# A fused two-layer transformer kernel on one core: the ReLU of one FFN quarter and the preparation of batches 5 to 7 are put in other slots

## The chip, the core and the metric

The kernel runs on one NeuronCore of one Trainium2 chip. The time is the device time of one execution in microseconds. Before the change it was 320.94 us (median of 3 runs, 319.62 to 321.09). Most executions of one kernel agree within 0.3%.

## The reference

Two pre-norm layers are computed on x of shape (8, 256, 128), float32, one after the other, for each of 8 batch items:

```python
x = x + L0_attn(layernorm(x))      # 16 heads of 8; RoPE; causal
x = x + L0_ffn(layernorm(x))       # relu(x @ W1 + b1) @ W2 + b2, inner size 512
x = x + L1_attn(layernorm(x))      # 16 heads of 8; with gain and biases; not causal
x = x + L1_ffn(layernorm(x))       # silu(gate) * up, integer weights, inner size 384
```

The attention of layer 0 softmaxes (q.k + 0.1 (q*q).(k*k)) / sqrt(8) twice, once with q and k and once with their halves rotated, and mixes the two results with a gate: 0.5 (o1 + o2) + 0.05 o1 o2 gate. Then comes the output weight Wo. The attention of layer 1 is a plain softmax attention without an output weight.

## The kernel before

**Phases and slots.** The attention is done in 16 phases of one batch item each: phases 0 to 7 are layer 0 of items 0 to 7, phases 8 to 15 are layer 1 of items 0 to 7. A phase has 16 slots, one for each head. Every engine runs its own copy of the same loop, `for i in range(-1, NPH + 2): for s in range(H)`, and in each slot it does what is due there. Engines meet by semaphores alone; each engine executes in the order in which its loop issues. Within a slot the items of the attention come first, and the steps of the tables below after them.

In slot s of phase i TensorE makes the scores of the next phase for the row maximum (L925 and L926 in layer 0, `scores(i + 1, s)`), then the shifted, transposed scores of this phase (L952, L954 or L956, `shifted(i, s)`). VectorE takes the row maxima (L752, L754), ScalarE exponentiates the shifted scores (L590, `exp`) into a ring of 8 buffers PB, and in layer 0 GpSimd sets the part above the diagonal to zero for two slots at once in each odd slot (`cut`, L466 and L469). TensorE multiplies the probabilities with the values (`pv`, L978) in four groups: in slots 6, 10 and 14 and, for the last, in slot 2 of the next phase. The group of slot 6 needs the cuts of slots 1 and 3, that of slot 10 the cuts of slots 5 and 7, that of slot 14 the cuts of slots 9 and 11. The shifted scores of slot s need the exp of slot s - 2, the scores of slot s need the maximum of slot s - 3.

**What else is due in a slot.** Three hand-written tables place the rest. `STEP` gives, for each layer, the (phases later, slot) of each step that follows an item's attention. For layer 0 item b these are: transposes of the attention output (`oT0`, L987), normalisation (`norm_o`, L764 and L766), the gate product on GpSimd (`zg`, L488), its use on VectorE (`z`, L797), transposes (`zT`, L994), the product with Wo (`wo`, L1000), the addition to x with the statistics of the next norm (`add_wo`), the norm on GpSimd (`norm1`), transposes (`xT1`), the first FFN. The first FFN makes its hidden layer in four quarters. TensorE makes quarters 0 and 1 into one PSUM bank in slot 1 (`h0`, L1008), ScalarE takes them out with ReLU and bias into HR (`relu0`, `relu1`, L604), then TensorE makes quarters 2 and 3 into the same bank in slot 5 (`h1`, L1008) and ScalarE takes them out in slots 6 and 7. `h1` waits until `relu1` has emptied the bank. The products with W2 (L1021) are due in slots 7 and 8. All this is done for item b two phases after its attention, thus in phases 2 to 9.

**Preparation of items 3 to 7.** Items 0 to 2 are prepared ahead of the loop. `STAGE_A` gives the slots for items 3 to 7, counted from the start of phase 0, so that 42 is slot 10 of phase 2. Its steps are: `bn`, the statistics on VectorE (L685, L689); `norm`, on GpSimd (L420, L421, L423 and two of L430, into XN); `xT`, the transposes on TensorE (L875), and in the same slot their copy to XT on ScalarE (L547); `q`, `k`, `v`, the projections (L889, L895); `rot_q`, `rot_k`, the rotation on GpSimd (L439), with the products on VectorE (L711) ahead of it in the slots of `q` and `k`; `sq_q`, `sq_k`, squares on ScalarE (L552); `hi`, two casts to 16 bit on ScalarE (L564); `lo`, two subtractions for the rest on VectorE (L716), which are then stored to DRAM by SyncE's queue (`store0`), from which the stacked operands of the scores are loaded. In ScalarE's loop a slot's exp comes first, then the copy of the attention output (slot 11), then the ReLUs, then the table `STAGE_A`.

SyncE's list divides each phase in two: `store0` of an item comes early in the phase if the slot of `lo` modulo 16 is under 4, and late otherwise.

Of the kernel before, what the change touches and what calls it, by code (L numbers as in the profile page):

```python
# [40 lines left out]


STEP = ({"oT0": (1, 4), "norm_o": (1, 5), "zg": (1, 6), "z": (1, 7), "zT": (1, 9), "wo": (1, 10), "add_wo": (1, 11),
# [30 lines left out]

STAGE_A = {3: dict(bn=None, norm=None, xT=-8, q=-6, k=-5, v=-3, rot_q=-4, rot_k=-3, sq_q=-4, sq_k=-2, hi=-1, lo=1),
           4: dict(bn=-2, norm=0, xT=3, q=5, k=6, v=7, rot_q=7, rot_k=8, sq_q=8, sq_k=10, hi=12, lo=14),
           5: dict(bn=2, norm=4, xT=13, q=15, k=17, v=18, rot_q=18, rot_k=20, sq_q=19, sq_k=21, hi=22, lo=24),
           6: dict(bn=12, norm=15, xT=26, q=28, k=29, v=30, rot_q=30, rot_k=32, sq_q=31, sq_k=33, hi=40, lo=42),
           7: dict(bn=31, norm=35, xT=42, q=44, k=45, v=46, rot_q=46, rot_k=52, sq_q=47, sq_k=53, hi=55, lo=57)}
A_BANK = {3: (6, 6, 7, 6), 4: (6, 6, 7, 6), 5: (6, 7, 6, 7), 6: (6, 6, 7, 6), 7: (6, 6, 7, 6)}  # L80


# [1104 lines left out]
```

## Time and profile before

| | us |
|---|---|
| median of 3 runs | 320.94 |
| profiled execution, its own time | 320.94 |
| its span | 319.0 |
| TensorE, matmuls | 292.7 (92%) |
| VectorE | 252.6 (79%) |
| ScalarE | 217.0 (68%) |
| GpSimd | 176.8 (55%) |
| mean granted clock of TensorE, as a share of full speed | 0.973 |

The span is the time from the first to the last instruction in the profile. Matmuls are pipelined, so a busy TensorE is not TensorE at its peak. A row of the timeline gives start, length, engine, line of the kernel, operation, what it writes and reads, the shapes, and how many instructions are merged in it; a bracket at its end tells how long the engine had been idle before and which instruction ended that. PE is TensorE (PEld its weight loads), DVE VectorE, ACT ScalarE, POOL GpSimd, SP SyncE. Times in a row are us from the start of the span. A phase i begins here with the exp of its slot 0: 33.10 (phase 0), 50.15, 67.84, 86.31, 103.98, 121.20, 138.42, 155.70, 173.54 (phase 8), 192.12.

### The profile page before, as it was taken

How to read it: one execution, taken by the hardware profiler on the slowest of the kernel's cores; microseconds unless marked ns; L12 is line 12 of the kernel's file. 1: busy time of each engine (PE TensorE's matmuls, PEld its weight loads, DVE VectorE, ACT ScalarE, POOL GpSimd, SP SyncE). 2: the span in 40 equal slices, each digit the busy share in tenths (PEclk: the TensorE clock that was granted, in tenths of full speed). 3: DMA queues.
4: the chain of work that ended last, by engine and by line, in shares of the span. 5: the costliest groups of instructions: out<-in, count | busy, mean ns of one | idle time of the engine just before them, and what ended most of it. 6: DMA issues, size and time to landing. Idle time of an engine off the chain costs nothing.

```text
span 319.0 us, 8438 instructions
## 1 busy us (share of the span) xinstructions
PE 292.7 (92%) x2852; PEld 209.1 (66%) x2852; DVE 252.6 (79%) x1000; ACT 217.0 (68%) x494; POOL 176.8 (55%) x406
## 2 busy tenths in 40 slices
PE   6769799899999999999999999999999999999945
PEld 4545566677776777777687766776666565655634
DVE  7878988987969877676777776779798989895464
ACT  7661566776676868685867767787778767677621
POOL 5642767778695868687777523527272717170210
PEclk9976799999999999999999999999999999999997
DMA  6977224411313121211212010021312111100001
GB/s 194 340 167 167 66 55 116 117 51 52 108 46 94 44 83 53 85 51 40 73 37 70 22 43 27 25 60 28 77 26 62 42 44 27 44 3 19 17 1 33
DMA packets 23178, 21.59 MB, mean 68 GB/s; under 512 B 2944, under 2 KB 20096, under 8 KB 23136
## 3 DMA queue, kind: packets, MB, share of 16 engines
q1 hardware_dynamic: 23136, 21.05, 23.9%
q8 instruction: 23, 0.38, 0.5%
q14 instruction: 19, 0.16, 0.2%
HBM read 13.18 MB, written 7.34 MB: 64 GB/s over the span
## 4 chain that ended last, share of the span: by engine, by line
PE 51%; DVE 25%; POOL 13%; issue 6%; ACT 4%; POOLq 0%; ACTq 0%; DVEq 0%
PE bank L978 11%; DVE NM L757 7%; PE bank L952 5%; PE bank L1008 4%; PE bank L1021 4%; PE bank L928 4%; POOL XN L430 3%; PE bank L929 3%; POOL RS L423 3%; POOL PB L469 3%; PE bank L956 3%; DVE JUNK L754 3%; PE bank L1067 2%; PE bank L1053 2%; PE bank L875 2%
## 5 line engine op out<-in xcount | busy, mean ns | idle before, releaser
L590 ACT ACTIVATE PB<-bank 128x384 f32<-128x384 f32 (+1 forms) x256 | 134.6, 545 | 47.7 <-PE bank L954 23.9
L757 DVE TENSOR_REDUCE NM<-bank 128x2 f32<-128x512 f32 x128 | 83.8, 684 | 21.0 <-PE bank L929 20.6
L952 PE MATMUL bank<-QS,KS 128*128 128x256 f16 x256 | 70.2, 275 | 2.4 <-ACT PB L590 1.6
L978 PE MATMUL bank<-PB,VP 128*32 128x256 f32 (+1 forms) x1024 | 61.7, 358 | 1.0 <-ACT PB L590 0.9
L754 DVE CUSTOM_DVE_ANT_0 JUNK<-bank,MSF 128x256 bf16<-128x256 f32 x128 | 53.7, 419 | 0.0
L752 DVE CUSTOM_DVE_ANT_0 JUNK<-bank,MSF 128x128 bf16<-128x128 f32 x128 | 36.3, 284 | 17.6 <-PE bank L926 17.5
L978 PEld LDWEIGHTS bank<-PB,VP 128*32 128x32 f32 x1024 | 26.7, 109 | 24.0 <-issue 9.5
L469 POOL TENSOR_SCALAR_AFFINE_SELECT PB<-PB 128x512 f32<-128x512 f32 x64 | 41.8, 654 | 0.0
L926 PE MATMUL bank<-KS,QS 96*128 96x256 f16 x128 | 35.8, 283 | 0.0
L928 PE MATMUL bank<-KS,QS 96*128 96x256 f16 x128 | 35.2, 275 | 0.4
L929 PE MATMUL bank<-KS,QS 96*128 96x256 f16 x128 | 34.6, 271 | 0.0
L956 PE MATMUL bank<-QS,KS 128*128 128x256 f16 x128 | 34.4, 271 | 0.0
L925 PE MATMUL bank<-KS,QS 96*128 96x128 f16 x128 | 29.1, 228 | 4.0 <-DMA KS<-scr 2.0
L952 PEld LDWEIGHTS bank<-QS,KS 128*128 128x128 f16 x256 | 24.7, 96 | 11.9 <-ACT PB L590 9.1
L466 POOL TENSOR_TENSOR HELD<-EPSC 128x1 f32<-128x1 f32 x64 | 13.4, 209 | 30.0 <-ACT PB L590 29.9
L954 PE MATMUL bank<-QS,KS 128*128 128x128 f16 x128 | 28.0, 219 | 0.0
L420 POOL TENSOR_TENSOR VE<-MV,EPSC 128x2 f32<-128x2 f32 x32 | 6.7, 208 | 37.5 <-DVE MV L689 37.5
L430 POOL TENSOR_SCALAR XN<-xs,NMN,RS 128x128 f32<-128x128 f32 x54 | 24.6, 465 | 2.8
L458 POOL CAST HGL<-HG 128x256 f16<-128x256 f32 x15 | 6.0, 398 | 32.6 <-DVE HG L786 32.6
L423 POOL TENSOR_TENSOR RS<-VE,EPSC 128x2 f32<-128x2 f32 x32 | 22.6, 706 | 2.5
L875 PE MATMUL bank<-IDF,XN 128*128 128x128 f32 x64 | 13.4, 292 | 8.5 <-DVE XN L696 2.9
L889 PE MATMUL bank<-XT,W 128*128 128x256 f32 x64 | 19.8, 448 | 0.9 <-ACT XT L547 0.6
(101 smaller groups left out, 604.3 us busy)
## 6 DMA issues: line engine op xcount, KB each, us to landing
scr<-PR SPq DMA_DIRECT2D x16, 256.0 KB, 2.7
QS<-scr SPq DMA_DIRECT2D x16, 128.0 KB, 2.7
QS<-scr SPq DMA_DIRECT2D x32, 64.0 KB, 2.8
KS<-scr SPq DMA_DIRECT2D x32, 64.0 KB, 2.8
KS<-scr SPq DMA_DIRECT2D x16, 128.0 KB, 2.9
scr<-PR SPq DMA_DIRECT2D x16, 128.0 KB, 1.9
out_x<-xs SPq DMA_DIRECT2D x8, 128.0 KB, 1.9
W<-in_w SPq DMA_DIRECT2D x1, 576.0 KB, 5.9
```

The source lines that it names most:

```text
L430: ins = pool.tensor_scalar(XN[n][p][:, t], xs[:, b * TPB + t], NMN[:, n, p, t:t + 1], RS[:, n, p, t:t + 1], ALU.add, ALU.mult)
L469: pool.affine_select(out=pr, in_=pr, compare_op=ALU.is_ge, fill=0.0, base=0, pattern=[[0, 4], [1, P]], channel_multiplier=-1).then_inc(s_c ...
L590: act.activation(PB[:, s % RING, 0:n], scored(i, s)[:, 0:n], ACT.Exp).then_inc(s_e, 1)
L752: dve.tensor_tensor_reduce(JUNK[:, g % 3, 0], o[:, 0:P], MSF[:, 1], -1.0, 3e38, ALU.add, ALU.min, accum_out=m[:, s, 0:1])
L754: dve.tensor_tensor_reduce(JUNK[:, g % 3, 1:3], o[:, P:3 * P].rearrange("q (n k) -> q n k", n=2), MSF[:, :], -1.0, 3e38, ALU.add, ALU.min, ...
L757: dve.tensor_reduce(m[:, s, 0:2], o[:, :].rearrange("q (n k) -> q n k", n=2), AX.X, ALU.max, negate=True).then_inc(s_mx, 1)
L926: ins = pe.matmul(o[:, P:3 * P], q[:, P:2 * P], k[:, :], start=True, stop=True)
L928: pe.matmul(o[:, 0:S], q[:, 0:P], k[:, :], start=True, stop=True)
L929: ins = pe.matmul(o[:, S:2 * S], q[:, P:2 * P], k[:, :], start=True, stop=True)
L952: pe.matmul(o[:, 0:S], k[:, 0:P], q[:, :], start=True, stop=True)
L956: ins = pe.matmul(o[:, S:2 * S], k[:, P:2 * P], q[:, :], start=True, stop=True)
L978: ins = pe.matmul(o, v, pr, start=(g % 2 == 0 and kt == 0), stop=True, skip_group_check=True)
```

## The change

Two tables have other numbers in them; no instruction is added or taken away.

```diff
-"relu1": (2, 3)
+"relu1": (2, 4)
...
-           5: dict(bn=2, norm=4, xT=13, q=15, k=17, v=18, rot_q=18, rot_k=20, sq_q=19, sq_k=21, hi=22, lo=24),
-           6: dict(bn=12, norm=15, xT=26, q=28, k=29, v=30, rot_q=30, rot_k=32, sq_q=31, sq_k=33, hi=40, lo=42),
-           7: dict(bn=31, norm=35, xT=42, q=44, k=45, v=46, rot_q=46, rot_k=52, sq_q=47, sq_k=53, hi=55, lo=57)}
+           5: dict(bn=6, norm=10, xT=13, q=15, k=17, v=18, rot_q=18, rot_k=20, sq_q=19, sq_k=21, hi=22, lo=24),
+           6: dict(bn=18, norm=22, xT=27, q=28, k=29, v=30, rot_q=30, rot_k=32, sq_q=31, sq_k=33, hi=35, lo=37),
+           7: dict(bn=34, norm=39, xT=43, q=44, k=45, v=46, rot_q=46, rot_k=52, sq_q=47, sq_k=53, hi=55, lo=57)}
```

The first edit holds for every item: `relu1` is done one slot later. For item 5 `bn` and `norm` are later (slots 6 and 10 of phase 0). For item 6 `bn` goes to slot 2 of phase 1, `norm` to slot 6 of phase 1, `xT` to slot 11 of phase 1, while `hi` and `lo` are earlier, in slots 3 and 5 of phase 2. For item 7 `bn`, `norm` and `xT` go to slots 2, 7 and 11 of phase 2.

## Rows read from the trace of the kernel before

**Rows 1.** The page, section 1, and one row of section 5 (idle time before, last).

```profile
PE 292.7 (92%) x2852; PEld 209.1 (66%) x2852; DVE 252.6 (79%) x1000; ACT 217.0 (68%) x494; POOL 176.8 (55%) x406
...
L685 DVE BATCH_NORM_STATS2 STAT<-xs 128x6 f32<-128x128 f32 x64 | 15.3, 282 | 0.4
```

**Rows 2.** Busy time by stretch (start:end, length, busy), phases 2 and 5.

```profile
67.84:86.31 18.47, 17.47 (x181) 13.32 (x178) 15.54 (x89) 12.83 (x33) 13.44 (x33) 1.00 0.26 77
...
121.20:138.42 17.22, 16.64 (x180) 12.87 (x180) 12.69 (x82) 12.50 (x32) 12.94 (x33) 1.00 0.22 65
```

**Rows 3.** The chain of waits, in order of time: start, length, what; phase 5.

```profile
125.81 1.03 PE bank L1008 x4
...
132.52 0.64 PE bank L1000 x4
```

**Rows 4.** Timeline of phase 5, slots 3 to 5 (start, length, engine, line).

```profile
124.73 0.49 ACT L590 ACTIVATE PB<-bank 128x384 f32<-128x384 f32 x1
...
125.12 0.47 ACT L604 ACTIVATE HR<-bank,SM 128x256 f32<-128x256 f32 x1
...
124.81 0.22 PE L954 MATMUL bank<-QS,KS 128*128 128x128 f16 x1
...
125.70 0.30 PEld L1008 LDWEIGHTS bank<-XT,W 128*128 128x128 f32 x2
```

**Rows 5.** Timeline of phase 8, slots 3 to 5.

```profile
177.28 0.60 ACT L590 ACTIVATE PB<-bank 128x512 f32<-128x512 f32 x1
...
177.78 0.47 ACT L604 ACTIVATE HR<-bank,SM 128x256 f32<-128x256 f32 x1
...
178.36 0.73 PEld L1008 LDWEIGHTS bank<-XT,W 128*128 128x128 f32 x4
```

**Rows 6.** Timeline of phase 0: GpSimd, then TensorE.

```profile
37.85 0.19 POOL L420 TENSOR_TENSOR VE<-MV,EPSC 128x2 f32<-128x2 f32 x1
...
39.05 0.88 POOL L430 TENSOR_SCALAR XN<-xs,NMN,RS 128x128 f32<-128x128 f32 x2
...
45.42 0.64 POOL L469 TENSOR_SCALAR_AFFINE_SELECT PB<-PB 128x512 f32<-128x512 f32 x1
...
46.53 0.39 PE L875 MATMUL bank<-IDF,XN 128*128 128x128 f32 x2
...
47.26 0.86 PE L978 MATMUL bank<-PB,VP 128*32 128x256 f32 x16
```

**Rows 7.** Timeline of phase 1, slots 6 to 10.

```profile
57.22 0.73 POOL L488 TENSOR_TENSOR ZG<-Y,SM 128x256 f32<-128x256 f32 x1
...
58.88 1.74 DVE L716 TENSOR_TENSOR PR<-QR,PR 128x512 f16<-128x512 f32 x2
...
58.98 1.09 POOL L469 TENSOR_SCALAR_AFFINE_SELECT PB<-PB 128x512 f32<-128x512 f32 x1
...
60.13 0.86 PE L978 MATMUL bank<-PB,VP 128*32 128x256 f32 x16 [0.19 <-POOL PB L469]
```

**Rows 8.** Timeline of phase 1, slots 11 and 12.

```profile
62.40 1.10 PE L889 MATMUL bank<-XT,W 128*128 128x256 f32 x4
...
62.60 0.37 ACT L598 COPY OT<-bank 128x256 f32<-128x256 f32 x1
```

**Rows 9.** Timeline of phase 2, slot 8, then TensorE's waits in 60:87 (us, times, longest).

```profile
76.10 1.13 ACT L564 CAST PR<-QR 128x512 f16<-128x512 f32 x2
...
PE bank L994 <- DVE Z L797: 0.5, 1, 0.5
...
PE bank L935 <- DVE NM L754: 0.4, 1, 0.4
...
PE bank L875 <- DVE TQ L711: 0.2, 1, 0.2
```

**Rows 10.** Busy time by stretch, before and in TensorE's lower clock (PEclk).

```profile
32.00:34.00 2.00, 0.56 (x5) 0.38 (x6) 1.96 (x18) 1.58 (x4) 0.58 (x3) 1.00 0.00 0
...
36.00:38.00 2.00, 1.99 (x11) 1.61 (x12) 1.96 (x13) 0.96 (x3) 2.00 (x6) 0.50 0.59 181
```

2 rows, old and new, of the table STEP are left out of this document.

## The prediction

> **What bounds the kernel now.** I read the page first: TensorE is busy for 92% of the span, VectorE for 79%, GpSimd for 55% [rows 1]. Next the busy time by phase. A phase that carries only the steady work lasts 17.22 us, with TensorE busy for 16.64 of them; phase 2, which also prepares items 6 and 7, lasts 18.47 [rows 2]. Then the chain inside a steady phase: the second half of the first FFN's input product (h1, L1008) lies on it at 125.81, and from there it runs in TensorE's own order to the Wo product at 132.52 [rows 3]. So in phases 2 to 9, where all edited steps but the first few lie, a late instruction of TensorE is a later end, unless it eats a wait that stands there already. Last I read the timeline around each edit. "Slot" is the step of the common loop, and each engine takes its steps in slot order.
>
> **relu1, one slot later (eight times, phases 2 to 9).** Nothing is removed or added; ScalarE runs exp of slot 4 ahead of relu1 and not behind it. But h1 writes the bank that relu1 empties, and TensorE issues it in slot 5. Now: exp of slot 3 at 124.73, relu1 at 125.12 for 0.47, so done at 125.59; TensorE starts h1's first weights at 125.70, without idling [rows 4]. The cover is thus 0.11. Afterwards exp of slot 4, whose scores are complete at 124.81 + 0.22 = 125.03, starts at 125.12; relu1 follows after an exp's issue distance, 125.12 - 124.73 = 0.39, at 125.51, and ends at 125.98. h1 starts there, 0.3 late. Behind the waiting h1 on TensorE are the scores of slots 6 and 7, the PV products and everything to Wo, so it is lost [rows 3]. The earlier exp of slot 4 buys nothing: its user (the shifted scores of slot 6) stands behind h1. Phases 3 to 7: 5 x 0.3 = 1.5. In phases 8 and 9 an exp covers 512 columns and holds the next one back 177.78 - 177.28 = 0.50; relu1 then ends at 177.78 + 0.50 + 0.47 = 178.75 against h1's start at 178.36, 0.4 to 0.45 [rows 5]. Two such: 0.9.
>
> **Item 5: statistics slot 2 to 6, norm slot 4 to 10 (phase 0).** The norm is a GpSimd sequence from 37.85 to 39.05 + 0.88 = 39.93, 2.08 long [rows 6]. The transposes that read it stay in slot 13, at 46.53, so it had 6.6 us to spare. In its new place it follows the cut of slot 9, which ends at 45.42 + 0.64 = 46.06: done at 48.14, and the transposes start 1.6 late. Behind it on GpSimd waits the cut of slot 11 (0.14 for the small add ahead of it, and 0.64): 48.92. The PV group of slot 14, at 47.26, needs that cut: again 1.66 late, so both cost the same time once. I take 1.7; below, if exps that now hold TensorE up in these slots hide part, 1.0; above, 2.1. The upper end is this: next to VectorE's subtraction L716 a cut took 1.09 and not 0.64 [rows 7], and the subtractions of item 4 are due in slot 14.
> The Trainium skill (SBUF — State Buffer, "Who interferes with whom") says that a VectorE instruction with two inputs in SBUF shuts out a GpSimd instruction that reads SBUF for its whole length. The 1.09 agrees. By the rule the displaced cut would always pay the 0.45 and the sum would be 6.7; by the undisturbed rows it is 6.3, and the end 2.1 already covers it.
> The statistics cost VectorE 2 x 0.28 and two short aggregates [rows 1]; in slot 6 they put off maxima whose users trail by two slots. Between 0 and 0.6, and what they cost falls ahead of the wait for the norm, which swallows it: 0.
>
> **Item 6: statistics 12 to 18, norm 15 to 22, transposes 26 to 27, high cast 40 to 35, low 42 to 37.** The norm lands in slot 6 of phase 1, behind the gate product that ends at 57.22 + 0.73 = 57.95 [rows 7]. It ends at 60.03 in place of idle time, but the cut of slot 7, now at 58.98, comes after it: 60.03 + 0.14 + 0.64 = 60.81, and the PV group of slot 10, now at 60.13, needs it: 0.7, up to 1.2 with the subtractions of rows 7 beside it. I take 0.8. What the norm leaves (GpSimd at the start of phase 1) gives nothing: the cut there frees early, but its PV group is in slot 6.
> The transposes in slot 11 have their copy on ScalarE behind exp and the OT copy of slot 11. The OT copy starts at 62.60; 0.25 to 0.37 later the XT copy can start, and it takes 0.37, so it ends at 63.0. The projection in slot 12, now at 62.40, starts then: 0.6 [rows 8]. Bounds 0.2 and 0.8.
> The high casts go from slot 8 to slot 3 of phase 2, between exp 3 and exp 4. Two take 1.13 [rows 9], about 1.0 until the next can start. With relu1 behind exp 4 they stand in its way as well: h1 of phase 2 is 0.3 + 1.0 = 1.3 late. In their old slot 8 nothing of TensorE waited for them. The low subtraction moves with them and leaves VectorE before the Wo addition. The store of the result keeps its place in SyncE's list (slots 10 and 5 are both past the point where the list divides), and no DMA is moved.
>
> **Item 7: statistics 31 to 34, norm 35 to 39, transposes 42 to 43.** The norm no longer stands ahead of the gate product of phase 2. Three waits of TensorE there can go: 0.5 for Z, 0.4 for the maxima, 0.2 ahead of a transpose [rows 9], together -1.1, at best; if they stay, 0. With TensorE 1.3 late from slot 5 they go almost surely. The transposes cost 0.6, as for item 6. Phase 2: 1.3 + 0.6 - 1.1 = 0.8.
>
> **Sum.** 1.7 (phase 0) + 0.8 + 0.6 (phase 1) + 0.8 (phase 2) + 1.5 (3 to 7) + 0.9 (8 and 9) = 6.3. The profiled execution took 320.94 (span 319.0 and 1.94 around it), and that is the median also. Predicted: 327.2.
>
> **Rivals.**
> (a) Only relu1 costs. The moved norms and transposes come just in time, the high casts are paid for by the three waits. For it: GpSimd is busy only 55% of the span [rows 1]. Against it: the 1.6 in phase 0 is an instruction order with no slack in it. 1.5 + 0.9 = 2.4, and about 0.3 in phase 2: 323.6.
> (b) The 1.6 us in which TensorE waits in phase 0 lower its clock. For it: the granted clock was 1.00 in 32:34 and 0.50 in 36:38, the lower of its two levels, 1.2 GHz, after TensorE had been busy for 0.56 of the 2 us from 32 [rows 10]. Against it: there it idled for 1.44 of 2 us, here one wait of 1.6 stands between full slots. 36:38 alone, all at the lower level, does in 2 us what would take about 1; if two such stretches follow the wait, up to 2 us are lost, and I take 1.4 of it as an estimate between one and two: 328.6.
> The Trainium skill (TensorE: Matmul & The Clock Gate, "Part 1: The HAM clock gate") ties the lower level to an idle engine. Here the row shows that it fell although TensorE had worked in between (0.56 of the 2 us), so the trace is stricter than the rule; by the rule (b) would not happen and 327.2 would stand.
> (c) Faster. The place is the crossing of phases 1 and 2. Phase 2 lasts 18.47 and a steady one 17.22: an excess of 1.25. If this excess is made by norms and casts that run too early (GpSimd's norm ahead of the gate product, VectorE's low subtraction ahead of the Wo addition) and phases 0 and 1 hold something like it, the new slots give 1.25 + 0.5 + 0.5 back. That decides once h1 really has more than the 0.11 of slack that I read, as it would if exp 4 did not come first: 320.94 - 2.2 = 318.7. Against it: the starts read above.
> (d) No effect: moved steps are covered and TensorE's 0.3 waits vanish in others: 320.9.
>
> **Chances.** Forecast 0.58, (a) 0.15, (b) 0.15, (c) 0.07, (d) 0.05. A measurement of this kernel tells about 0.5% (1.6 us) from no change. Slower by more is the forecast with (a) and (b): 0.88; faster 0.07; same 0.05. The range goes from just under (a), 323.2, to the upper ends of the forecast and (b), 327.2 + 0.4 + 0.4 + 1.4 = 329.4, say 329.6.
>
> **What would show it.** In each of phases 3 to 9 exp 3, exp 4, relu1 in this order, and TensorE idle for about 0.3 ahead of h1, ended by ScalarE's HR. In phase 2 about 1.3 there, unless the casts found room. In phase 0 a wait of about 1.6 ahead of the transposes of slot 13, ended by GpSimd's XN. In slot 12 of phases 1 and 2 a wait ended by the XT copy. Steady phases of 17.5 in place of 17.22. I am wrong if h1 does not idle, or if phases 0 to 2 end no later than now.

## The result: 2.9% slower, and more than forecast

The changed kernel takes 330.49 us in the median (328.73 to 331.34, 4 runs), against 321.01 for the kernel before on the same chip (4 runs). The ratio is 1.0291, with a 95% interval of 1.0250 to 1.0333. Forecast were 327.2 us and a range of 323.2 to 329.6. The direction was right; the size was too small, and the range missed the time by 0.9 us. The cost in us of an experiment below is worked out from its measured ratio, so it can differ by some tenths from the difference of the two medians.

The profiled execution of the changed kernel took 328.89 us with a span of 326.9, so it is one of the shorter ones. Its page, sections 1 and 4 (rows of before: [rows 1]):

```profile
PE 292.8 (90%) x2852; PEld 208.5 (64%) x2852; DVE 252.1 (77%) x1000; ACT 216.8 (66%) x494; POOL 176.5 (54%) x406
...
PE 55%; DVE 22%; POOL 9%; issue 7%; ACT 6%; POOLq 0%; ACTq 0%; DVEq 0%
```

Every engine does the same number of instructions in the same busy time as before, within 0.5 us. The 7.9 us more of span are waits alone.

The length of each phase in us, from the exp of its slot 0 to that of the next, read from the timelines of several kernels (the experiments are described below):

| phase | before | changed | relu1 alone | all moves but relu1 | item 6 norm alone | transposes alone |
|---|---|---|---|---|---|---|
| start of phase 0 | 33.10 | 33.96 | 33.94 | 34.81 | 34.10 | 33.74 |
| 0 | 17.05 | 17.37 | 16.01 | 17.37 | 16.00 | 16.00 |
| 1 | 17.69 | 19.96 | 17.68 | 19.96 | 20.69 | 18.46 |
| 2 | 18.47 | 19.73 | 18.04 | 18.54 | 18.47 | 18.97 |
| 3 | 17.67 | 17.45 | 17.73 | 17.46 | 17.67 | 17.45 |
| 4, 5, each | 17.22 | 17.60 | 17.60 | 17.22 | 17.22 | 17.22 |
| 6 | 17.27 | 17.65 | 17.66 | 17.27 | 17.28 | 17.27 |
| 7 | 17.84 | 18.23 | 18.24 | 17.85 | 17.85 | 17.84 |
| 8 | 18.58 | 19.06 | 19.07 | 18.58 | 18.58 | 18.58 |
| 9 | 18.46 | 18.95 | 18.95 | 18.46 | 18.46 | 18.46 |
| 10 to 14 | 78.88 | 78.88 | 78.85 | 78.86 | 78.86 | 78.88 |
| 15 and end | 29.53 | 30.49 | 29.47 | 30.50 | 29.79 | 30.26 |

The phases repeat from kernel to kernel within 0.03 us wherever the instruction order and TensorE's clock are the same, so that a difference of 0.4 us can be read from single profiles. Three entries differ for another reason, which is the clock: the start (33.1 to 34.8), phase 0 of the kernel before, which holds a spell of the lower clock (without it 16.00 or 16.01), and the end. Against 16.00 for phase 0 the changed kernel is 1.37 longer there, 2.27 in phase 1, 1.26 in phase 2, 0.22 shorter in phase 3, 1.54 longer in phases 4 to 7 and 0.97 in phases 8 and 9: 7.2 us. The prediction had 6.3 for the same sum. (Start and phase 0 together end at 51.33 in place of 50.15, which is 1.18 and makes it 7.0 as one adds it up from the two profiles.)

The end is 0.96 longer in the profiled execution. Busy time by stretch at the end of the changed kernel (start:end, length, TensorE's busy time, its weight loads, VectorE, ScalarE, GpSimd, then PEclk, DMA share, GB/s):

```profile
315.90:317.90 2.00, 0.57 (x2) 0.20 (x2) 0.94 (x3) 0.00 (x0) 0.70 (x1) 0.90 0.00 0
317.90:319.90 2.00, 1.09 (x6) 0.78 (x7) 0.42 (x1) 0.39 (x2) 0.00 (x0) 0.50 0.23 66
319.90:321.90 2.00, 2.00 (x11) 1.47 (x10) 1.53 (x4) 1.06 (x3) 0.00 (x0) 0.50 0.00 0
321.90:323.90 2.00, 2.00 (x11) 2.00 (x10) 0.94 (x3) 0.07 (x1) 0.00 (x0) 0.50 0.00 0
```

The same work in the kernel before:

```profile
312.00:314.00 2.00, 2.00 (x12) 1.32 (x11) 1.18 (x4) 0.82 (x3) 0.00 (x0) 0.57 0.01 3
314.00:316.00 2.00, 2.00 (x12) 2.00 (x12) 1.21 (x3) 0.34 (x1) 0.00 (x0) 0.58 0.00 0
```

The last products of these kernels run at the lower clock, after stretches in which TensorE had little to do (busy 0.57 of 2 us from 315.9). In the kernel before the clock has 0.57 and 0.58 there and is back at 1.00 for the last stretch. Here it is 0.50 throughout. The kernel with relu1 alone has 0.56 and 0.59 and an end of 29.47; the one with all moves but relu1 has 0.50 and an end of 30.50. The kernel with the transposes alone has an end of 30.26 and the one with item 6's norm alone one of 29.79. Nothing ties this to one of the edits.

### relu1: the wait ahead of h1

A steady phase again, slots 3 to 5, timeline of ScalarE and TensorE in the changed kernel (rows of before: [rows 4]):

```profile
129.60 0.87 ACT L590 ACTIVATE PB<-bank 128x384 f32<-128x384 f32 x2
130.36 0.48 ACT L604 ACTIVATE HR<-bank,SM 128x256 f32<-128x256 f32 x1
...
130.46 0.22 PE L954 MATMUL bank<-QS,KS 128*128 128x128 f16 x1
...
130.95 0.73 PEld L1008 LDWEIGHTS bank<-XT,W 128*128 128x128 f32 x4 [0.50 <-ACT HR L604]
130.98 1.10 PE L1008 MATMUL bank<-XT,W 128*128 128x256 f32 x4 [0.30 <-ACT HR L604]
```

The two exps are now merged in one row and relu1 stands behind them, as foreseen. h1's first matmul comes 130.98 - 129.60 = 1.38 after exp 3. Before it came 125.73 - 124.73 = 1.00 after:

```profile
125.73 1.10 PE L1008 MATMUL bank<-XT,W 128*128 128x256 f32 x4
```

The chain of the changed kernel shows what lies between:

```profile
129.62 0.32 issue
...
129.99 0.48 ACT PB L590
130.47 0.37 ACT HR L604
130.84 0.14 issue
130.98 1.10 PE bank L1008 x4
```

relu1 ends at 130.84, its first weights follow at 130.95 and the matmul at 130.98, 0.11 and 0.14 later. In the kernel before, relu1 ended at 125.12 + 0.47 = 125.59 and the same two followed at 125.70 and 125.73: again 0.11 and 0.14. The 0.11 to the weights is the same in all of phases 2 to 9 of both kernels. So h1 already started as soon as relu1 let it before the change, and the 0.11 that the prediction read as cover was none. The profile shows no idle time there, but a slight delay: h1's matmul started 0.14 after the one ahead of it (L954 at 125.59), while L987, which also follows an L954 (124.81), started 0.06 after it (124.87). relu1 ends 1.24 after exp 3 in place of 0.86, and the whole 0.38 reaches h1: 0.38 a phase, not 0.3, and 0.48 to 0.49 in phases 8 and 9. Over the whole kernel TensorE's waits list the new one eight times:

```profile
PE bank L1008 <- ACT HR L604: 3.6, 8, 1.3
PE bank L889 <- ACT XT L547: 1.9, 3, 0.7
PE bank L978 <- POOL PB L469: 1.7, 1, 1.7
```

(The number before the first comma is the sum in us, then the times, then the longest.) The 1.3 is that of phase 2, the second line has the two late projections with 0.65 each, and the third is the PV group that the next part is about.

### Item 5 and item 6: the norms

Phase 0, slots 9 to 14, GpSimd and TensorE in the changed kernel (rows of before: [rows 6]):

```profile
45.24 0.64 POOL L469 TENSOR_SCALAR_AFFINE_SELECT PB<-PB 128x512 f32<-128x512 f32 x1
45.84 0.20 POOL L420 TENSOR_TENSOR VE<-MV,EPSC 128x2 f32<-128x2 f32 x1
45.99 0.20 POOL L421 TENSOR_TENSOR NMN<-MV,EPSC 128x2 f32<-128x2 f32 x1
...
47.07 0.87 POOL L430 TENSOR_SCALAR XN<-xs,NMN,RS 128x128 f32<-128x128 f32 x2
...
48.05 0.64 POOL L469 TENSOR_SCALAR_AFFINE_SELECT PB<-PB 128x512 f32<-128x512 f32 x1
...
48.00 0.44 PE L875 MATMUL bank<-IDF,XN 128*128 128x128 f32 x2 [1.48 <-POOL XN L430]
```

The norm is 2.1 long (45.84 to 47.94) and TensorE waits 1.48 for it. The subtractions L716 that were expected beside it did not run then: VectorE's maximum waited for the same TensorE. The transposes come 48.00 - 33.96 = 14.04 after the start of the phase; in the kernel with relu1 alone, whose phase 0 is that of before at full clock, they come 12.38 after. They are thus 1.66 late, and so is the PV group of slot 14 (1.67). But the phase is only 1.37 longer, since 0.3 come back behind it, where TensorE otherwise waits for exps and copies; 1.7 was forecast. The statistics in slot 6 are not free either: TensorE waits 0.58 for the maxima at 43.66, which it does in every kernel that has this move and in no other. What part of the 1.66 this makes was not taken apart.

Phase 1, slots 6 to 10, in the changed kernel (rows of before: [rows 7]):

```profile
59.23 0.41 POOL L421 TENSOR_TENSOR NMN<-MV,EPSC 128x2 f32<-128x2 f32 x1
59.72 0.71 POOL L423 TENSOR_TENSOR RS<-VE,EPSC 128x2 f32<-128x2 f32 x1
60.53 1.48 POOL L430 TENSOR_SCALAR XN<-xs,NMN,RS 128x128 f32<-128x128 f32 x2
61.98 0.19 POOL L466 TENSOR_TENSOR HELD<-EPSC 128x1 f32<-128x1 f32 x1
62.12 0.63 POOL L469 TENSOR_SCALAR_AFFINE_SELECT PB<-PB 128x512 f32<-128x512 f32 x1
...
59.16 0.43 DVE L797 SCALAR_TENSOR_TENSOR Z<-ZG,Y 128x256 f32<-128x256 f32 x1
...
60.06 1.29 DVE L716 TENSOR_TENSOR PR<-QR,PR 128x512 f16<-128x512 f32 x2
...
62.81 0.86 PE L978 MATMUL bank<-PB,VP 128*32 128x256 f32 x16 [1.69 <-POOL PB L469]
```

In the kernel before, VectorE's Z and its subtractions stand in just this place:

```profile
57.98 0.43 DVE L797 SCALAR_TENSOR_TENSOR Z<-ZG,Y 128x256 f32<-128x256 f32 x1
```

In the changed kernel the norm is 2.9 long (59.09 to 61.98). Its XN pair takes 1.48 beside the subtractions and 0.87 in phase 0; its NMN takes 0.41 beside Z and 0.20 alone. The cut of slot 7 and the PV group of slot 10 follow, 1.69 of waiting where there were 0.19.

### The profile page after: what moved, and what is told of

Its sections match the earlier page's. It is cut to its first block, busy times and chain, and to the rows that moved or that the text cites. A ratio compares the mean times of both kernels' runs of the same rounds, so it can differ in the third digit from the quotient of the medians.

```text
span 326.9 us, 8438 instructions
## 1 busy us (share of the span) xinstructions
PE 292.8 (90%) x2852; PEld 208.5 (64%) x2852; DVE 252.1 (77%) x1000; ACT 216.8 (66%) x494; POOL 176.5 (54%) x406
## 4 chain that ended last, share of the span: by engine, by line
PE 55%; DVE 22%; POOL 9%; issue 7%; ACT 6%; POOLq 0%; ACTq 0%; DVEq 0%
PE bank L978 12%; DVE NM L757 7%; PE bank L1008 5%; PE bank L952 5%; PE bank L1021 5%; PE bank L928 3%; PE bank L929 3%; POOL XN L430 2%; PE bank L1067 2%; PE bank L956 2%; PE bank L926 2%; PE bank L889 2%; PE bank L1053 2%; ACT PB L590 2%; PE bank L875 2%
## 5 line engine op out<-in xcount | busy, mean ns | idle before, releaser
L978 PE MATMUL bank<-PB,VP 128*32 128x256 f32 (+1 forms) x1024 | 61.7, 358 | 2.5 <-POOL PB L469 1.7
L978 PEld LDWEIGHTS bank<-PB,VP 128*32 128x32 f32 x1024 | 26.7, 109 | 25.6 <-issue 9.3
L469 POOL TENSOR_SCALAR_AFFINE_SELECT PB<-PB 128x512 f32<-128x512 f32 x64 | 41.1, 643 | 0.0
L954 PE MATMUL bank<-QS,KS 128*128 128x128 f16 x128 | 27.8, 217 | 0.0
L925 PEld LDWEIGHTS bank<-KS,QS 96*128 96x128 f16 x128 | 12.8, 100 | 13.5 <-DVE NM L754 6.2
```

Of the source, the lines that this page charges most:

```text
L469: pool.affine_select(out=pr, in_=pr, compare_op=ALU.is_ge, fill=0.0, base=0, pattern=[[0, 4], [1, P]], channel_multiplier=-1).then_inc(s_c ...
L925: pe.matmul(o[:, 0:P], q[:, 0:P], k[:, 0:P], start=True, stop=True)
L978: ins = pe.matmul(o, v, pr, start=(g % 2 == 0 and kt == 0), stop=True, skip_group_check=True)
```

## The experiments

All ratios are against the kernel before, measured in turn with it on the same chip, with their 95% intervals.

### relu1 alone

```diff
-"relu1": (2, 3)
+"relu1": (2, 4)
```

> The kernel before with relu1 alone one slot later. My theory (h1 waits for relu1 behind exp 4): a wait of 0.3 to 0.5 us ahead of h1 in each of phases 2 to 9, phases 4 to 6 of about 17.60 in place of 17.22, in all 2.8 to 3.2 us slower than before, about 324. Rival (the steady phases became longer for another reason, such as the norms' new places disturbing what follows): under 1 us slower, no wait ahead of h1. Rival (clock): if more of TensorE's lower clock comes with any slower schedule, this kernel too is about 1.5 us above the sum, near 325.5.

Measured: 323.17 us (12 runs) against 321.47, ratio 1.0064 (1.0037 to 1.0091), about 2.1 us. The steady phases are the ones of the changed kernel to 0.01, so their growth is relu1's alone. The total is below the 2.8 to 3.2 that I expected, since phase 2 is 0.43 shorter: the list of TensorE's waits in it holds h1's 0.3 but no longer the 0.5 for Z and the 0.2 of [rows 9]. There the late h1 costs nothing.

### relu1 two slots later

```diff
-"relu1": (2, 3)
+"relu1": (2, 5)
```

> The kernel before with relu1 alone two slots later, behind exp of slot 5. Theory (h1 waits for relu1 behind each exp that is put ahead of it): h1 waits for exp 5 too, whose scores come just ahead of h1; phases 4 to 6 last 17.22 + 1.0 to 1.1, so about 18.3, and the whole is 7.5 to 8.5 us slower than before. Rival (the cost is one fixed hand-over whatever the number of exps): 0.4 a phase as for one slot, 2 to 3 us slower.

Measured: 329.11 us (6 runs) against 321.70, ratio 1.0247 (1.0203 to 1.0290): 7.9 us. Phases 4 and 5 last 18.34 and 18.33. Timeline of ScalarE and TensorE in phase 5:

```profile
127.16 0.87 ACT L590 ACTIVATE PB<-bank 128x384 f32<-128x384 f32 x2
128.27 0.49 ACT L590 ACTIVATE PB<-bank 128x384 f32<-128x384 f32 x1 [0.24 <-PE bank L954]
128.66 0.47 ACT L604 ACTIVATE HR<-bank,SM 128x256 f32<-128x256 f32 x1
...
129.27 1.10 PE L1008 MATMUL bank<-XT,W 128*128 128x256 f32 x4 [1.04 <-ACT HR L604]
```

Exp 5 can start only when TensorE has made its scores just ahead of h1; then relu1 comes, then h1, and TensorE stands for 1.04. relu1 ends at 129.13 and the matmul follows 0.14 later, as in the other two kernels. The cost follows what is put ahead of relu1: 0.38, then 1.12 a phase. It is no fixed cost of one hand-over.

### All moves of items 5 to 7, without relu1

```diff
-           5: dict(bn=2, norm=4, ...
+           5: dict(bn=6, norm=10, ...
-           6: dict(bn=12, norm=15, xT=26, ... hi=40, lo=42),
+           6: dict(bn=18, norm=22, xT=27, ... hi=35, lo=37),
-           7: dict(bn=31, norm=35, xT=42, ...
+           7: dict(bn=34, norm=39, xT=43, ...
```

> The kernel before with all moves of items 5 to 7 and relu1 in its old slot. My theory: the waits of phases 0 to 2 remain but for the one ahead of h1 in phase 2, which needs relu1 behind the casts; about 1.6 (phase 0) + 1.5 + 0.65 (phase 1) + 0.6 (phase 2) less up to 1.1 for waits that go: 3.3 us slower, near 324.3, steady phases 17.22. Rival (clock): the long wait in phase 0 lowers TensorE's clock in most executions, and the median is 1.5 to 3 us above that, 326 to 327, at a mean granted clock about 0.01 lower. Rival (interaction): stages and relu1 cost much less apart than together, so that both add to clearly under 9 us.

Measured: 324.96 us (6 runs), ratio 1.0108 (1.0073 to 1.0143), 3.5 us. The steady phases are 17.22 again. Phases 0 and 1 are the changed kernel's, 17.37 and 19.96; phase 2 is 18.54, not 19.73. The phases add up to the 3.5 (1.37 + 2.27 + 0.07 - 0.21), so there is nothing left for a lower clock: the six executions have mean clocks of 0.968 to 0.974, as the kernel before has. That speaks against the rival that the two new waits by themselves lower the clock, since both are here as long as in the changed kernel (1.49 in phase 0, 1.69 in phase 1). And 1.2 us of the change belong to neither part: they arise in phase 2 when both are there. Together the two parts cost 5.6 us when they are measured apart and 9.5 as one, and the phases explain 1.6 of that difference (19.73 against 18.54 + 18.04 - 18.47). The other 2.3 is in no phase of the profiles; the parts on the clock below come back to it.

### Item 6's casts early, and relu1 late

```diff
-"relu1": (2, 3)
+"relu1": (2, 4)
-           6: dict(... hi=40, lo=42),
+           6: dict(... hi=35, lo=37),
```

> The kernel before with item 6's casts and subtractions early and relu1 one slot later. Theory (the two casts stand ahead of exp 4 and so of relu1): h1 of phase 2 waits 1.34 us, phase 2 lasts about 1.0 longer than with relu1 late alone (18.04), and the whole is 2.8 to 3.4 us slower than before. Rival (the casts cost nothing even so, what is lost at h1 is won back at Z and the maxima): 2.1 us slower, as with relu1 late alone.

Measured: 324.94 us (10 runs) against 321.60, ratio 1.0094 (1.0065 to 1.0123), 3.0 us. Phase 2 lasts 19.08, 1.04 more than with relu1 alone. TensorE's waits in it:

```profile
PE bank L1008 <- ACT HR L604: 1.3, 1, 1.3
PE bank L935 <- DVE NM L754: 0.4, 1, 0.4
```

So that is the part of neither: with relu1 in slot 3 it comes ahead of the casts and they cost nothing, with relu1 in slot 4 it stands behind exp 4, and exp 4 behind the casts.

### Item 5's norm alone

```diff
-           5: dict(bn=2, norm=4, ...
+           5: dict(bn=6, norm=10, ...
```

> The kernel before with item 5's statistics and norm alone moved (slots 6 and 10). My theory by instruction order: TensorE waits 1.5 us for XN in slot 13 of phase 0, 1.3 to 1.7 us slower than before. Clock theory: the wait also makes the lower clock more frequent, 2.5 to 4 us slower in the median, and a mean granted clock of about 0.96 in most executions. Third: it is hidden, 0.

Measured: 323.35 us (12 runs) against 321.47, ratio 1.0052 (1.0026 to 1.0078), 1.7 us. TensorE's longest wait for XN in phase 0 is 1.5. The 1.7 is near the 1.37 of the instruction order; the clock adds little here, the mean over these executions being 0.974 against 0.972. (The profiled execution, 324.56 us, is the slowest of the twelve. Its clock falls at 38, ten us ahead of the new wait, and its phase 0 lasts 18.63.)

### Item 6's norm alone, and without the subtractions beside it

```diff
-           6: dict(bn=12, norm=15, ...
+           6: dict(bn=18, norm=22, ...
```

> The kernel before with item 6's statistics and norm alone moved (slots 18 and 22). My theory: GpSimd's norm of about 2.9 us, stretched by VectorE's subtractions and gate product beside it, holds the cut of slot 7 and with it the PV group of slot 10: a wait of 1.5 us there, 1.3 us slower. Theory of the prediction (undisturbed length 2.08): 0.7 to 0.8 us slower. Rival: the cut would have been late anyway, 0.

Measured: 323.67 us (12 runs), ratio 1.0057 (1.0031 to 1.0083), 1.8 us. The wait of 1.7 is there, and the phase grew by 3.0 us, not 1.5. Busy time by stretch of this kernel in phase 1 (columns as above):

```profile
58.00:60.00 2.00, 1.12 (x10) 0.81 (x10) 2.00 (x7) 1.95 (x6) 1.82 (x4) 1.00 0.71 178
60.00:62.00 2.00, 0.42 (x4) 0.20 (x8) 1.22 (x9) 0.60 (x2) 2.00 (x7) 0.88 0.15 39
62.00:64.00 2.00, 2.00 (x20) 1.38 (x13) 0.00 (x0) 0.00 (x0) 0.74 (x2) 0.50 0.82 252
```

TensorE was busy for 1.12 and 0.42 of two stretches of 2 us; then its granted clock is at 0.50, the lower of its two levels, while it works without a pause. This execution thus pays the wait and after it about 1.5 us of slow work. It is the mechanism of rival (b), in phase 1 and not in phase 0. It does not come each time: the profiled executions of the changed kernel and of the one with all moves but relu1 have the same two waits here (0.83 or 0.84, then 1.69) and stay at 1.00.

The second kernel also moves item 5's low subtractions away:

```diff
-           5: dict(... hi=22, lo=24),
+           5: dict(... hi=22, lo=26),
-           6: dict(bn=12, norm=15, ...
+           6: dict(bn=18, norm=22, ...
```

> The kernel before with item 6's statistics and norm moved (18, 22), and besides item 5's low subtractions two slots later (24 to 26), so that VectorE's subtractions don't run beside the norm. Theory (the norm is stretched by them from 2.1 to 2.9 us): the XN instruction of 1.05 us takes 0.45, the wait ahead of the PV group of slot 10 in phase 1 is 1.0 to 1.2 in place of 1.69. Rival (the length comes from the instruction order alone): the wait stays 1.6 to 1.7.

Measured: 323.02 us (12 runs) against 321.70, ratio 1.0046 (1.0021 to 1.0072). Its timeline in phase 1:

```profile
57.83 0.41 POOL L421 TENSOR_TENSOR NMN<-MV,EPSC 128x2 f32<-128x2 f32 x1
...
59.14 0.88 POOL L430 TENSOR_SCALAR XN<-xs,NMN,RS 128x128 f32<-128x128 f32 x2
...
60.82 0.86 PE L978 MATMUL bank<-PB,VP 128*32 128x256 f32 x16 [1.10 <-POOL PB L469]
```

XN is back at 0.88 and TensorE's wait falls from 1.69 to 1.10. So 0.6 of the wait were made by VectorE's two-input instructions. This agrees with the rule of the Trainium skill that the prediction drew on (SBUF — State Buffer, "Who interferes with whom"), and the price is larger than it was taken for, since it was paid by the norm, whose XN pair took 1.48 in place of 0.88, and not by the cut. NMN still takes 0.41 here, beside Z, which was not moved.

### The transposes of items 6 and 7 alone

```diff
-           6: dict(... xT=26, ...
+           6: dict(... xT=27, ...
-           7: dict(... xT=42, ...
+           7: dict(... xT=43, ...
```

> The kernel before with the transposes of items 6 and 7 alone one slot later. Theory of the prediction: the projection in slot 12 waits 0.65 us for the XT copy in phases 1 and 2, 1.2 us slower than before, each phase 0.6 longer. Rival (the wait is taken out of a later one: the Z, maxima and XN waits at the end of the phase): 0 to 0.5 us.

Measured: 322.62 us (12 runs) against 321.60, ratio 1.0033 (1.0006 to 1.0061), 1.1 us. The wait of 0.65 for the XT copy is there twice (1.3 in the list of waits). Phase 1 grows by 0.77 and phase 2 by 0.50, and phase 3 shrinks by 0.22; the forecast had 0.6 twice.

### The changed kernel again

> The changed kernel once more, for another profile of it. Clock theory: beside the phases' sum of 7 us its median holds about 2 us of lower clock, which the first profile did not show after 30 us; another execution shows the granted clock at 0.50 for some us after the waits of phase 0 or phase 1, and that phase is 1.2 to 1.7 us longer than in the first profile (17.37 and 19.96). Rival (another slow-down that is not in these phases): phases 0 and 1 the same, another stretch longer.

No edit. Measured: 330.67 us (6 runs) against 321.60, ratio 1.0269 (1.0227 to 1.0311). The profile again fell on a short execution (328.68 us); its phases are the same to 0.02. It caught no lower clock in phases 0 to 14, and so it does not tell where the long executions lose their time. What the executions themselves give is the size. Of 27 of the changed kernel the 6 at a mean granted clock of 0.974 took 329.1 us in the mean, and the 14 at 0.962 or 0.964 took 330.9. The kernel before stood at 0.973 in 64 of its 89 executions, and these took 321.5. At nearly the same clock the change thus costs 7.6 us, near the 7.0 to 7.2 of the phases, and the lower clock that about half of the executions of the changed kernel have costs 1.8 more.

### The waits filled

In the changed kernel TensorE transposes the identity `IDF` into the PSUM bank that it is about to use, 11 times ahead of its wait for XN in phase 0 and 13 times ahead of the PV group of slot 10 in phase 1. Nobody reads the result.

```diff
+            def fill(m, n):
+                for _ in range(n):
+                    pe.transpose(m[:, 0:P], IDF[:, :], IDF[:, :])
+
+            def fill_ahead(name, b, n):
+                k, c = place[name, b]
+                pe.wait_ge(s_free[k], c - 1)
+                fill(bank[k], n)
...
                 else:
+                    if b == 5:
+                        fill_ahead("xT0", 5, 11)
                     pe.wait_ge(s_xn[0], b + 1 - EARLY)
...
+                    if i == 1 and s == 10:
+                        fill_ahead("xT0", 6, 13)
                     if s in PV and 0 <= i < NPH:
```

> The changed kernel with extra transposes of the identity on TensorE (their result is not used): 11 ahead of its wait for XN in slot 13 of phase 0, 13 ahead of the PV group of slot 10 in phase 1. Each is about 0.11 us, so they fit in the waits of 1.5 and 1.7 us and delay nothing. Clock theory: TensorE is busy through both waits, the lower clock that most executions of the changed kernel catch there no longer comes, the mean granted clock rises from 0.968 to 0.974 or more and the median falls by 1 to 2 us, to 328.5 to 329.5. Rival (the 2 us over the sum of the parts are lost elsewhere): clock and median stay, 330.5.

Measured: 328.67 us (6 runs), ratio 1.0221 (1.0180 to 1.0262), while the kernel before had 321.70. That is 1.8 to 2.0 us less than the changed kernel, with the two kernels' intervals of the ratio overlapping in part (1.0227 to 1.0311 for the second measurement of the changed one). The mean granted clock over the executions rose from 0.967 to 0.976. Phases 0 and 1 lasted 17.40 and 19.98 in the profiled execution: the extra work delays nothing and saves nothing in them when the clock is full. So what the fillers save goes with the mean clock and not with the waits' own length.

One filler at a time, to see which wait brings it:

> The changed kernel with the 11 extra transposes in the wait of slot 13 of phase 0 alone. If it is this wait that brings the lower clock: median 328.7, mean granted clock 0.976, as with both fillers. If it is the wait of phase 1: as the changed kernel, 330.5 at 0.968.

> The changed kernel with the 13 extra transposes ahead of the PV group of slot 10 in phase 1 alone. If it is this wait (1.7 us, with one of 0.8 ahead of it in slot 9) that brings the lower clock: median 328.7, mean granted clock 0.976. If it is the wait of phase 0: 330.5 at 0.968. If both bring a part: each filler alone gives about half, 329.6 at 0.972.

Measured: with the filler of phase 0 alone 329.14 us (ratio 1.0251, 1.0218 to 1.0284), mean clock 0.971; with that of phase 1 alone 328.74 us (ratio 1.0232, 1.0196 to 1.0267), mean clock 0.972; the kernel before 321.37. The times don't separate the two fillers from each other or from both together: the intervals overlap. The profile of the first caught a fall of the clock after the wait of phase 1. TensorE's timeline in phase 1, with no filler in this wait:

```profile
64.98 1.22 PE L989 MATMUL bank<-PB,VP 128*32 128x256 f32 x16 [1.70 <-POOL PB L469]
66.13 1.23 PE L1011 MATMUL bank<-W,ZT 128*128 128x128 f32 x4
```

And its busy time by stretch (columns as above):

```profile
64.00:66.00 2.00, 1.02 (x16) 0.51 (x16) 0.63 (x6) 0.00 (x0) 2.00 (x7) 0.83 0.34 98
66.00:68.00 2.00, 2.00 (x13) 1.68 (x10) 0.29 (x3) 0.00 (x0) 0.14 (x1) 0.50 0.52 166
```

(L989 and L1011 are L978 and L1000 of the other kernels; the added lines shift the numbers.) The PV group takes 1.22 and not 0.86, the Wo product 1.23 and not 0.71, and the phase 21.15 in place of 19.96: 1.2 us for one fall of the clock. (Its phase 0 lasts 18.63, with another fall at 38, long ahead of the wait that is filled.) With the filler there, the same place in the second kernel:

```profile
62.80 1.59 PE L880 MATMUL bank<-IDF 128*128 128x128 f32 x13
64.65 0.64 PE L987 MATMUL bank<-PB,VP 128*32 128x256 f32 x8 [0.26 <-POOL PB L469]
```

Its phase 1 lasts 19.96. This execution too is a long one (330.71 us, mean clock 0.969), though the wait of 1.49 in its phase 0 is not filled and the clock does not fall behind it. Against the changed kernel's profile it loses 1.6 us ahead of phase 0, which begins at 35.57, and 0.24 in phase 0, where the clock falls at 36 as it does in the kernel before. No profile of any of these kernels shows a fall behind the wait of slot 13 in phase 0.

### The two useful moves

Phase 2 shows that two of the edits are good by themselves: item 7's norm out of the way of the gate product, item 6's casts ahead of their time, both with relu1 in slot 3.

```diff
-           6: dict(... hi=40, lo=42),
-           7: dict(bn=31, norm=35, ...
+           6: dict(... hi=35, lo=37),
+           7: dict(bn=34, norm=39, ...
```

> The kernel before with only two moves: item 7's statistics and norm later (34, 39), item 6's casts and subtractions earlier (35, 37), relu1 in its old slot. Theory: with relu1 ahead of the casts nothing of TensorE waits for them; the waits for Z (0.5), the maxima (0.4) and ahead of a transpose (0.2) in phase 2 go, phase 2 lasts 17.6 to 17.9 in place of 18.47, phase 3 0.2 less: 0.7 to 1.0 us faster than before, near 320.5. Rival: the low subtraction in slot 5 holds VectorE and phase 2 gains nothing: 0.

Measured: 320.50 us (12 runs) against 321.60, ratio 0.9974 (0.9943 to 1.0004): the interval still reaches 1. Phase 2 is 17.89 in place of 18.47, and the waits for Z and ahead of the transpose are gone from it. The gain of 0.58 is seen in the phase and too small to be told in the total.

With TensorE kept busy in three waits as well (11 transposes in slot 0 of phase 0, 22 ahead of the last item's xT3, 7 ahead of its gu0):

```diff
                         m = into("mr1", i)
+                        if i == 0:
+                            fill(m, 11)
...
+                        if b == B - 1:
+                            fill_ahead("xT3", b, 22)
                         pe.wait_ge(s_xn[3], b + 1)
...
+                    if c == B - 1:
+                        fill_ahead("gu0", c, 7)
                     pe.wait_ge(*emptied("xT3", c))
```

> The two useful moves (item 7's norm later, item 6's casts earlier) and extra transposes of the identity on TensorE in waits: 11 in slot 0 of phase 0, 22 ahead of the last item's transposes xT3 and 7 ahead of its gu0. Clock theory: the lower clock of phase 0 (1.05 us, in part of the executions) and of the last 10 us (0.5 to 1 us) goes; 1 to 2 us faster than the two moves alone, 1.5 to 2.5 faster than before, near 319. Rival (the clock of these stretches does not hang on such waits, or the fillers outlast them): the same as the two moves alone, 320.5.

Measured: 319.73 us (12 runs) against 321.70, ratio 0.9946 (0.9919 to 0.9974). This one is faster than the kernel before by about 0.5%. Its interval overlaps that of the two moves alone (0.9943 to 1.0004), so what the fillers add to the moves is not told by the times. Busy time of its phase 0, and of 0.2 us more than its phase 15 with the end, which last 29.26 (for the kernel before, the two lasted 17.05 and 29.53):

```profile
34.95:51.06 16.11, 14.57 (x146) 9.99 (x144) 15.29 (x89) 10.35 (x28) 12.96 (x30) 1.00 0.24 70
289.70:319.00 29.30, 23.29 (x227) 16.72 (x224) 14.82 (x46) 13.06 (x31) 2.80 (x7) 0.98 0.07 19
```

The granted clock is 1.00 in phase 0 and 0.98 at the end; the mean over its 12 executions is 0.983, against 0.974 in the kernel before and 0.972 with the two moves alone.

## Why the prediction fell short, step by step

- **What bounds the kernel.** Right: a late instruction of TensorE is a later end. The phases carry most waits over whole; phase 0 gives 0.3 of 1.66 back, and phase 2 takes in some, where waits stood already.
- **relu1.** The mechanism was right and the doubled dose confirmed it. Mis-sized: 0.3 a phase, measured 0.38; in phases 8 and 9 0.45, measured 0.48. The step that failed is "The cover is thus 0.11": the 0.11 from relu1's end to h1's first weights stands in both kernels, in every phase, so it was no slack, and relu1's delay of 0.38, itself forecast as 0.39, reaches h1 whole. Phases 3 to 9 together: 2.4 forecast, and 1.54 + 0.97 - 0.22 = 2.3 measured. That the two sums agree is luck in part: phase 3 takes the late h1 in almost whole (17.73 with relu1 alone against 17.67), which was not foreseen.
- **Item 5.** The transposes 1.6 late and the PV group 1.66 late by forecast, 1.66 and 1.67 measured; 1.7 forecast for the phase, 1.37 measured. The exps that were named for the lower end did hide 0.3. The collision kept as the upper end did not occur. The statistics were put at nothing, and TensorE waits 0.58 for the maxima behind them.
- **Item 6's norm.** This term failed by size: 0.8 forecast with 1.2 as its end, 1.5 measured. The prediction took the norm's undisturbed 2.08 and put the collision on the cut. In truth VectorE's subtractions and Z ran beside the norm and made it 2.9, as the timeline of before would have allowed one to see: they run from 57.98 and until 60.62 there, just where the norm was to go. This is the largest miss among the phases, 0.7.
- **The transposes.** 0.6 each, measured 0.65 as a wait, 0.77 and 0.50 in the phases. This was right with some luck: the recorded sum does not come out, as 62.60 + 0.25 + 0.37 is 63.2 and not 63.0. What made it come true is that exp and the OT copy of slot 11 start some 0.2 earlier when the XT copy no longer stands ahead of them, which the prediction does not mention.
- **The casts and relu1 in phase 2.** 1.3 ahead of h1, measured 1.34; phase 2 in all 0.8 forecast, 1.26 measured. All three waits that were to go did go or shrink (the maxima's from 0.4 to 0.1), but the phase's growth shows that only about 0.7 of the 1.1 was won. That is the 0.47 for Z and the 0.23 ahead of the transpose. The wait for the maxima ends at 86.39 in the kernel before, behind the start of phase 3 at 86.31, and what it gives back stands in phase 3, which is 0.22 shorter.
- **The clock.** The sum put this term at nothing and kept it as rival (b), with a chance of 0.15, in phase 0 only; the range's upper end held it once, at 1.4. Measured, it comes on top of the rest: about half of the executions of the changed kernel have a lower mean clock, and these take 1.8 us more than those at 0.974. Filling two waits gave back some 2 us of the median. The price of one fall was well sized: 1.2 us in the phase that the first filler's profile caught, about 1.5 with item 6's norm. The rule of the Trainium skill (TensorE: Matmul & The Clock Gate, "Part 1: The HAM clock gate") ties the lower level to an idle engine and was weighed there as the reason why it would not happen; an engine that still works between its waits fell all the same (busy 0.42 of the 2 us from 60, 1.12 of those before). What stays open is where and why. The kernel with all moves but relu1 has the same two waits of 1.5 and 1.7 us and shows no lower mean clock in six executions (0.968 to 0.974), so by these six the waits alone don't bring it; it appears in the kernel that has relu1's waits as well. Which stretches fall in the long executions of the changed kernel no profile shows.
- **The sum.** At nearly equal clock the change costs 7.6 us, of which 7.0 to 7.2 are phases, against 6.3 forecast; about 2 more are the clock. Two steps together put the time outside the range: the phases 0.9 above the sum, mostly by item 6's norm, and the clock, which was no term of it. With the phases as forecast and 1.8 for the clock, or with 7.2 for the phases and no clock, the time would have lain inside (329.0 and 328.1 from 320.94). What else the spread between executions holds (the start of phase 0 lay between 32.7 and 35.6 in the profiles) was not taken apart.

## What to carry to other kernels

In a kernel with a written-out order, price a moved step by what stands behind it on its own engine and, if it runs on GpSimd, by what VectorE runs beside it, and take its disturbed length from a row where both ran at once. A short distance between the end of one engine's step and the start of the next engine's is slack only if some row shows the second step starting sooner after the first. A step that empties a buffer should stand ahead of work that nobody waits for yet; two edits that are harmless alone may queue up in one slot. And where a change adds waits to TensorE of 1 to 2 us, compare mean clocks as well as times, keep the price of a fall of its clock ready as a term that comes on top, and try giving it something to do in the wait.

## What the runs showed of the hardware that was not expected

- TensorE's granted clock fell to 0.50 after waits of 0.83 and 1.69 us with 1.1 us of matmuls between them (57.9 to 58.8 and 59.9 to 61.6 in the kernel with item 6's norm), and stayed at 1.00 after the same two waits in the profiles of the changed kernel and of the one with all moves but relu1. How often it falls differs from one execution of a kernel to the next: the changed kernel took between 327.67 and 331.72 us, with mean clocks from 0.979 to 0.962.
- Filling waits with transposes whose result is not used raised the mean clock, from 0.967 to 0.976 in the changed kernel and to 0.983 in the last kernel, from 0.972 with its two moves alone.
- From the end of relu1 on ScalarE to the first weight load of h1 on TensorE it is 0.11 us in every phase from 2 to 9, in the kernel before as in the changed one. Such a dependence can bind without any idle time in the profile.
- A GpSimd instruction on 128x2 elements took 0.41 in place of 0.20 beside VectorE's Z (two inputs in SBUF, 59.16 to 59.59) and ended at 59.64, so that even a very small one is held up, about to the other's end.
